# Running sums in quarters, and another order of stores, gathers and tail weights in a mixture-of-experts kernel

**Profiler page.** One profiled execution on the slowest core, in us unless ns is written; L12 is line 12 of the kernel. 1 busy time (PEld: TensorE's weight loads), 2 busy tenths in 40 slices (PEclk: granted clock), 3 DMA queues, 4 the chain that ended last, 5 costly groups with the idle time before them and its releaser, 6 DMA issues.

```text
span 1437.7 us, 16244 instructions; the slowest of 8 cores (1414.9 to 1437.7 us)
## 1 busy us (share of the span) xinstructions
PE 1242.9 (86%) x4492; PEld 553.5 (38%) x4492; DVE 823.0 (57%) x1777; ACT 414.8 (29%) x654; POOL 667.5 (46%) x465
## 2 busy tenths in 40 slices
PE   4755268989998899999999999999988698999992
PEld 1214134444444444444444444444443232333330
DVE  4698756656666566645555566654343254556652
ACT  2234233323333233332233332333111122223320
POOL 0160454545555555545455544644424265645641
PEclk9976569999999999988889999999999899999997
DMA  9997176999999899998777999999959948566474
GB/s 284 324 307 249 45 249 205 186 258 232 249 225 251 221 233 253 241 235 231 200 199 218 241 210 245 227 241 253 257 131 278 348 76 298 79 185 183 51 210 126
DMA packets 58008, 313.88 MB, mean 218 GB/s; under 512 B 17392, under 2 KB 17776, under 8 KB 47408
## 3 DMA queue, kind: packets, MB, share of 16 engines
q0 software_dynamic: 41296, 234.42, 62.9%
q1 hardware_dynamic: 16480, 78.30, 18.9%
q10 hardware_dynamic: 144, 0.13, 0.1%
HBM read 362.21 MB, written 70.16 MB: 301 GB/s over the span
## 4 chain that ended last, share of the span: by engine, by line
DMA 35%; PE 34%; issue 9%; DVE 8%; POOL 7%; another core or an unknown queue 5%; ACT 1%; DVEq 0%; POOLq 0%; SPq 0%; ACTq 0%
PE ps L446 23%; DMA lt<-slots,rowsI 11%; DMA slots<-vals,posI 11%; DMA wsl<-WB,widx 5%; PE ps L479 3%; POOL out L1443 2%; PE accp L479 2%; DMA home<-x 2%; DMA out<-home,lt 2%; DMA tail<-WB,widx 2%; POOL slots L1352 2%; DMA out<-home,ltb 2%; PE ps L439 2%; DMA wsl<-wmod 2%
## 5 line engine op out<-in xcount | busy, mean ns | idle before, releaser
L446 PE MATMUL ps<-wsl,home 128*128 128x512 f32 x1600 | 739.7, 620 | 7.8 <-DVE home L930 4.1
L446 PEld LDWEIGHTS ps<-wsl,home 128*128 128x128 f32 x1600 | 312.0, 199 | 380.0 <-issue 380.0
L1392 POOL DMA_INDIRECT home<-h1s,lt x68 | 88.2, 1297 | 204.8 <-DMA lt<-slots,rowsI 168.5
L915 DVE SCALAR_TENSOR_TENSOR home<-gb,lt,home 128x1024 f32<-128x1024 f32 x68 | 89.3, 1313 | 158.4 <-ACT home L1193 145.7
L1373 POOL DMA_INDIRECT lt<-slots,rowsI x68 | 71.9, 1058 | 158.8 <-DMA slots<-vals,posI 107.0
L930 DVE TENSOR_TENSOR home<-ps,wsl 128x512 f32<-128x512 f32 x100 | 67.4, 688 | 93.9 <-PE ps L446 85.6
L1352 POOL DMA_INDIRECT slots<-vals,posI x64 | 74.2, 1160 | 86.8 <-DVE vals L767 42.3
L479 PE MATMUL ps<-wsl,home 128*64 128x512 f32 x384 | 93.3, 638 | 23.8 <-DMA wsl<-WB,widx 13.5
L375 PE MATMUL accp<-tail,cst 128*128 128x512 f32 x128 | 74.4, 711 | 37.9 <-issue 15.3
L1202 ACT COPY home<-ps 128x512 f32<-128x512 f32 x136 | 73.6, 587 | 89.3 <-PE ps L439 72.4
L1443 POOL DMA_INDIRECT out<-home,lt x50 | 83.0, 1661 | 26.2 <-DVE home L936 13.8
(11 more groups left out here) (169 smaller groups left out, 1366.6 us busy)
## 6 DMA issues: line engine op xcount, KB each, us to landing
wsl<-wmod SPq DMA_DIRECT2D x12, 2048.0 KB, 21.3
tail<-x SPq DMA_DIRECT2D x24, 512.0 KB
out<-tail SPq DMA_DIRECT2D x24, 512.0 KB
h1s<-tail SPq DMA_DIRECT2D x24, 512.0 KB
home<-x SPq DMA_DIRECT2D x8, 512.0 KB
h1s<-home SPq DMA_DIRECT2D x8, 512.0 KB
out<-wsl SPq DMA_DIRECT2D x6, 512.0 KB
lt<-slots,rowsI POOLq DMA_INDIRECT x68, 13.6
```

The source lines that it names most:

```text
L446: return mm(bank(j, og)[:, :], hT[:, s * D + k * 128: s * D + (k + 1) * 128], wsl[:, w * WS + k * D + og * 512: w * WS + k * D + og * 512 ...
L915: stt(Gt[:, s * D:(s + 1) * D], gb1[:], ltf[:, c:c + 1], t0[:], ALU.mult, ALU.add).then_inc(S["v_G"], 1)
L1392: eng.indirect_dma_start(out=hG[:, s * D:(s + 1) * D], out_offset=None, in_=h1s[0:tiles(j) * 128, :], in_offset=token(j), bounds_check=las ...
```

**Old kernel.**

| what | value |
|---|---|
| time, median of 3 runs | 1433.03 us (1428.29 to 1456.5) |
| profiled execution | 1439.33 us; span of its slowest core 1437.7 us, of the others 1414.9 to 1430.5 us |
| busy share of the span | TensorE 86%, VectorE 57%, GpSimd 46%, ScalarE 29% |
| 300 to 500 us: TensorE busy; granted clock; DMA share | 186.59 us; 0.96; 0.96 |
| 500 to 700 us | 198.29 us; 0.91; 0.93 |
| 700 to 900 us | 195.91 us; 0.93; 0.86 |
| 900 to 1050 us | 146.50 us; 1.00; 0.99 |
| 1100 to 1150 us (the tail begins) | 33.11 us; 0.83; 1.01 |
| 1150 to 1400 us | 234.58 us (the sum of five stretches) |
| 16 matmul instructions of 512 columns, 128 wide / 64 wide in pairs | 7.03 us (L446) / 3.65 us (L479) |
| a pass over half a tile out of PSUM (128x512): VectorE / ScalarE | 0.69 us / 0.69 us |
| GpSimd idle ahead of the tail's first list read, at 1071.75 us | 27.11 us, ended by VectorE `widx` L905 |

**Reference program.**

```python
mod = (_silu(c) @ wmod).reshape(16, 6, 1, -1)
sa, ca, ga, sb, cb, gb = (mod[:, n] for n in (0, 1, 2, 3, 4, 5))
ga = (2 * (ga >= 0) - 1) * jnp.maximum(jnp.abs(ga), 0.25)
gb = (2 * (gb >= 0) - 1) * jnp.maximum(jnp.abs(gb), 0.25)
h = _layernorm(x) * (1 + ca) + sa
x = x + ga * causal_mean(h)          # row t: the mean of rows 0 to t
h = _layernorm(x) * (1 + cb) + sb
probs = softmax(h @ gate_w.T)        # 8 experts, the 2 best are kept
comb = top_2(probs)
for e in range(8):
    out += (h @ expert_w[e].T + expert_b[e]) * comb[:, e]
x = x + gb * out
```

**Change tried.** The running sums of tiles from 8 on are made in four matmuls of 64 rows by 64 wide instead of two of 128 by 128: the triangular matrix has zeros between its two 64-row halves, and only its two blocks are used. The results lie in `accp` by quarters, so ScalarE and VectorE read them in four steps of 64x512 each. In the slots, the two stores (`put`) stand ahead of the first gather. The tail's units use the weight places in another order, beginning with the free one; its schedule is made one slot earlier, and the loads of weights stand elsewhere in the queue. The logits' last product stands between two halves of a block's product. In the front, `gather(0)` stands ahead of tile 8's `shift`, and two additions (`base`) wait for the eighth `h1`.

```diff
     def place_of(l):
-        return l % 2 if l < NU else (1, 0, 2)[(l - NU) % 3]
+        return l % 2 if l < NU else (2, 1, 0)[(l - NU) % 3]
...
+    def means(i):
+        return 2 * i if i <= LEAD else 2 * LEAD + 4 * (i - LEAD)
...
         def before(i):
             pe.wait_ge(S["v_z"], i + 1)
             if i:
-                pe.wait_ge(S["a_P"], 2 * i)
+                pe.wait_ge(S["a_P"], means(i))
+            if i >= LEAD:
+                for r in range(2):
+                    for h in range(2):
+                        ins = mm(acc[r][part[h], :], tri[i % 2][part[r], part[r]],
+                                 half(Z(i)[part[r], :], h), start=True, stop=True,
+                                 skip_group_check=True)
+                ins.then_inc(S["p_tri"], 2)
+                return
...
-        def second_half(j):
+        def second_half(j, tile=None):
...
             ins.then_inc(S["p_m0"], 1)
+            if tile is not None:
+                logits_b(tile)
...
@@ center, VectorE
+                m = C_LAST + i % 2
+                if i <= LEAD:
+                    stt(Z(i), accp[:, :], cst[:, m:m + 1], Z(i),
+                        ALU.mult, ALU.add).then_inc(S["v_z"], 1)
+                else:
+                    for r in range(2):
+                        for h in range(2):
+                            z = half(Z(i)[part[r], :], h)
+                            ins = stt(z, acc[r][part[h], :], cst[part[r], m:m + 1], z,
+                                      ALU.mult, ALU.add)
+                    ins.then_inc(S["v_z"], 1)
...
-            if s == NT + 1:
+            if s == NT:
                 n = schedule()
...
@@ mean, ScalarE
+            if i >= LEAD:
+                ac.wait_ge(S["p_tri"], 2 * i + 2)
+                for r in range(2):
+                    for h in range(2):
+                        eng.activation(half(X1(i)[part[r], :], h), acc[r][part[h], :], AF.Copy,
+                                       scale=cst[part[r], C_RECT + i:C_RECT + i + 1]
+                                       ).then_inc(S["a_P"], 1)
+                return
...
@@ base, GpSimd
-            elif i >= LEAD + 2:
+            elif i < LEAD + 2:
+                po.wait_ge(S["v_h1"], LEAD)
+            else:
                 po.wait_ge(S["v_x1"], i - 1)
...
         weights_a(0)
+        gather(0)
         shift(LEAD)
-        gather(0)
         gather(1)
...
         for s in range(LAG, LAG + NU):
-            gather(b + 2)
-            if s > NT:
-                weights_b(u + 1)
             if u >= 1:
                 put(b - 2)
                 put(b - 1)
+            gather(b + 2)
+            if s == NT + 1:
+                weights_b(u + 1)
+            elif s == NT + 2:
+                weights_a(u + 2)
+                weights_b(u + 2)
...
             slots(b + 5)
-            weights_a(u + 2)
+            if s <= NT + 1:
+                weights_a(u + 2)
+            if s == NT + 1:
+                weights_b(u + 2)
+            elif s == NT + 2:
+                weights_a(u + 3)
...
         for j in range(NF, NB):
             q = 2 * (j - NF)
-            if q:
-                if q + 2 < NTL:
-                    weights_b(load(NF + q + 2))
-            else:
-                weights_b(load(NF + 1))
-                weights_a(load(NF + 2))
+            if q == 0:
                 weights_b(load(NF + 2))
+            if q + 3 < NTL:
+                weights_a(load(NF + q + 3))
             if j + 2 < NB:
                 gather(j + 2)
+            if q + 3 < NTL:
+                weights_b(load(NF + q + 3))
             if j + 4 < NB:
                 slots(j + 4)
             if q:
                 put_unit(q - 1)
             else:
                 put(NF - 1)
-            if q + 3 < NTL:
-                weights_a(load(NF + q + 3))
-                weights_b(load(NF + q + 3))
-            put_unit(q)
             if q + 4 < NTL:
                 weights_a(load(NF + q + 4))
+                weights_b(load(NF + q + 4))
+            put_unit(q)
```

More of the change, by code:

```diff
@@ L185, in build_nc @@
     rowsI = sb("rowsI", [128, NB], I32)
-    ev = sb("ev", [128, 3 + NL])
+    ev = sb("ev", [128, 2 + NL])
     tb = sb("tb", [128, NTB])
@@ L488, in unit @@
             if q == 0:
-                pe.wait_ge(S["a_P"], 2 * NT)
+                pe.wait_ge(S["a_P"], means(NT))
                 pe.wait_ge(S["v_z"], NT)
@@ L573, in tensor_program @@
             turn(b + 2, min(s + 1, NT))
-            if s < NT:
-                logits_b(s)
-            second_half(b + 1)
+            second_half(b + 1, s if s < NT else None)
         for j in range(NF, NB):
@@ L595, in init @@
             eng.memset(ev[:], -1.0).then_inc(S["v_ini"], 1)
+            eng.memset(eq[:, 0:1], 0.0).then_inc(S["v_ini"], 1)
             ve.wait_ge(S["d_const"], 16)
@@ L656, in center @@
             if i:
-                ve.wait_ge(S["a_P"], 2 * i)
+                ve.wait_ge(S["a_P"], means(i))
                 ve.wait_ge(S["v_c"], i)
-                stt(Z(i), accp[:, :], cst[:, C_LAST + i % 2:C_LAST + i % 2 + 1], Z(i),
-                    ALU.mult, ALU.add).then_inc(S["v_z"], 1)
+                m = C_LAST + i % 2
[9 more added lines that the diff above has]
+                    ins.then_inc(S["v_z"], 1)
         def weigh(i):
             ve.wait_ge(S["v_b"], 4)
-            ve.wait_ge(S["a_P"], 2 * (i + 1))
+            ve.wait_ge(S["a_P"], means(i + 1))
             tt(X1(i), X1(i), abc[:], ALU.mult).then_inc(S["v_m"], 1)
@@ L729, in place_group @@
             ve.wait_ge(S["p_rg"], g + 1)
-            ve.wait_ge(S["v_ini"], 6)
+            ve.wait_ge(S["v_ini"], 7)
             ve.wait_ge(S["d_vals"], 16)
@@ L839, in choose @@
             else:
-                ve.wait_ge(S["v_ini"], 8)
+                ve.wait_ge(S["v_ini"], 9)
             if u:
@@ L876, in schedule @@
             ts(rows[:], cst[:, C_RB:C_RB + NTB], rb[:, 0:1], None, ALU.add).then_inc(sem, 1)
-            evm = ev[:, 3 + NU:3 + NL]
+            evm = ev[:, 2 + NU:2 + NL]
             eng.memset(evm, 0.0).then_inc(sem, 1)
@@ L900, in schedule @@
             eng.tensor_copy(rowsI[:, NF:NB], rows[:]).then_inc(sem, 1)
-            tt(eq[:], evm, ev[:, NU:NL], ALU.is_equal).then_inc(sem, 1)
+            tt(eq[:, 1:NTL], evm[:, 1:NTL], ev[:, NU:NL - 1], ALU.is_equal).then_inc(sem, 1)
             ts(tw[:], evm, 128.0, cst[:, C_P:C_P + 1], ALU.mult, ALU.add).then_inc(sem, 1)
```

**Outcome.** Change in run time: -1.2%.

| | before | after |
|---|---|---|
| time, median of 20 runs each | 1435.3 us | 1415.42 us |
| ratio | | 0.9875, 95% interval 0.9854 to 0.9896 |
| profiled execution | 1439.33 us | 1416.09 us |
| its cores, fastest to slowest | 1414.9 to 1437.7 us | 1373.6 to 1414.2 us |
| mean of its eight cores | 1423.0 us | 1392.2 us |

The change gains 1.25%, 18 us, where 42 were forecast; the time lies inside the range given. In the profiled executions the mean core gained 31 us, the slowest 23.5 (1437.7 to 1414.2).

What follows compares the result with a forecast made beforehand. The prediction took TensorE as the slots' limit, with GpSimd's queue making the remaining stops. Slots' stops 16, quarters 12, tail 12 and front 2 sum to 42 us: 1433 less 42 is 1391 us, range 1366 to 1425.

Steps and rivals of the forecast that it cites:

- The slots' stops: In the slots, stores ahead of the gather fit its 11.12 us wait; shift moves up, saving 16 of 22.9 us of flip waits.
- The quarters: Tile sums as four side-by-side matmuls take some 1 us, not 1.96; 22 us over 24 tiles, counted as 12 after costs.
- the strongest way to the other side: Slots: transfers turn saved time into weight waits, VectorE and ScalarE delay sums; about 1455 us; over 2% slower given 0.04.
- a lower clock: With the quarters, a lower granted clock may take back some of their 22 us; part of the cut to 12 us.
- The tail: In the tail, schedule a slot earlier and first unit in the free place cut TensorE's weight waits (13.5 and 6.7 us): 12 us.
- The front: In the front, gather 0 no longer stands behind a 2.35 us shift: 2 us.

**Why the prediction was wrong.**

It forecast 42 us; 18 were measured (0.9875), and 26 on another chip (0.9817). The direction was right, the size wrong, and the chance of 0.32 that it gave to a change within 2% is what came.

**The main cause.** The work that the quarters take off TensorE gave no time, because TensorE then waited longer for transfers (or, with the gather left in its old place, for GpSimd's shift). The forecast had counted 12 us in the tail and 30 in all the rest (stops in the slots, quarters, front). The tail's new order alone gave 13 us (0.9909), and the whole change without it 12 us (0.9918), so the missing gain is in the rest. On one chip the whole change measured 0.9817, and the same kernel with each tile's sums in two full matmuls again 0.9778 (intervals 0.9747 to 0.9887 and 0.9692 to 0.9863). In those two kernels' profiles, on the four cores that had no stretch of lower clock in either (0.81, below), the slots took 841.7 us either way: with the quarters TensorE was busy 7.8 us less and idle 7.7 us more. The waits are for gathered rows and for weights, 31.0 and 5.9 us a core in the changed kernel's first profile, against none and 1.1 before. With the slots' weights not loaded, and every issue in the changed order, no core waited for a gather in the slots, and they took 819.6 us instead of 876.4 (on another chip).

**The slots' stops, counted as 16 us.** This step took it that stores put ahead of a slot's first gather would fill the gather's wait for its list and cost nothing. The row that it read names TensorE's turn (L439) as what ended the 11.12 us, but the turn that the kernel makes this gather wait for was the one at 858.52, long done; over the slots the list ended 168.5 us of such waits, as the step had it. The flips' wait did fall as counted, by 16.4 us on core 7 (22.9 to 6.5) and 18 as a mean of the cores. What the step left out is what the gather meets behind the stores. On core 7 the stores' stops for the finished block grew from 4.3 to 120.3 us, and the gather stood behind them. On the cores where it went out no later than before, the rows took 19 to 26 us from issue to turn in the slots that waited, where 18.5 us had been enough at the shortest before; and TensorE came to the turn some 2 us earlier in the slot (18.2 instead of 20.3 us after the start of the sums). With the gather put back in front the turns' wait was gone and the flips waited 32 to 42 us a core. Part of the 16 us may still have come: with the quarters undone, the rest of the change measured 0.9797, the tail's part alone 0.9909 on the same chip, but their intervals overlap.

**The quarters, counted as 12 us.** This is the term that failed. The mechanism in TensorE was right: four matmuls of 64 rows by 64 wide run side by side, 1.09 against 1.96 us for a tile, and from its start to that of the next instruction 1.02 against 1.80. Over the 21 tiles in the slots that is 16 us of work. The step that failed is to count this work as time. With the gather left in its old place, on one chip, the flips waited 37.7 us a core with the quarters and 20.8 without, and the ratio was 0.9888 instead of 0.9909. What the prediction named as the strongest way to the other side, transfers that turn each saved microsecond into a wait, is what happened to the quarters. The other half of that rival didn't show: VectorE's added steps (1.7 us more per tile, 3.0 against 1.28, where 1.4 were counted) cost nothing that can be seen, as the kernel with the sums in two and only VectorE's step cut in four took 0.9790 against 0.9778. ScalarE's part couldn't be judged. The Trainium skill, page "TensorE: Matmul & The Clock Gate", section "Part 3: Packing small matmuls — row/col tiling", says that several small matmuls run at the same time in one array; the 1.09 us agree.

**The clock.** The forecast allowed for a lower clock with the quarters. The mean in the slots rose instead, from 0.956 to 0.972. Two things are in it. In the profiled execution before, six cores had nearly 160 us in the slots at 0.81 (on core 7 from 605 to 763 us, TensorE busy all the time), in the one after none; the kernel with the sums in two matmuls again had them on four cores in one execution and on none in another (on another chip), so this is not shown to be the change's work. It makes the slots' gain look larger, 12 us for the mean core against 6 on the two cores without it. And the new stops lower it: after a wait of 6.17 us for a gather the granted clock was 0.60 for 7.4 us, and a turn and eight matmul instructions took 7.58 us where the next slot took 4.69.

**The tail, counted as 12 us.** The first unit's weights now load under the last products of the slots. The stage gave more than counted, 24 us for the mean core and 16 for core 7, from whose rows the sum was worked out. But the sum left out the stores behind the last unit, which took back 5.1 us of the mean core's gain (19.3 to 24.4) and 6.7 of core 7's (21.87 to 28.54). That the 13 us measured for the tail alone come so near to 12 is in part luck, as the two misses cancel. With the faster tail the last five stores stand in a row, each started after the one before it had landed. The last four on core 7, from GpSimd's timeline after:

```profile
1381.67 1.43 POOL L1491 DMA_INDIRECT out<-home,ltb  x1 [13.47 <-DMA out<-home,lt]
1387.32 1.41 POOL L1491 DMA_INDIRECT out<-home,lt  x1 [4.21 <-DMA out<-home,ltb]
1392.97 1.41 POOL L1491 DMA_INDIRECT out<-home,ltb  x1 [4.24 <-DMA out<-home,lt]
1398.46 1.41 POOL L1491 DMA_INDIRECT out<-home,lt  x1 [4.08 <-DMA out<-home,ltb]
```

**The front, counted as 2 us.** It gave none: 200.2 us before and after. The quarters may have taken it back: with the sums in two the front was 2.8 us shorter than with quarters on one chip (194.4 against 197.2) and 2.4 on another (196.5 against 198.9), each from single executions.

**The slowest core.** The sum was made for one core, and the time is that of the slowest. Cores gained from 13.5 us (core 6, 1427.7 to 1414.2) to 46 us (core 0, 1430.5 to 1384.1). Core 6 gained 8 us in the tail (311.0 to 302.8), core 2 gained 31 (308.5 to 277.3). Core 6's tail moved 182 GB/s against 172 on core 2, which fits more loads of weights; that this is the reason was not tried.

What stays open: how much of the new waits is the order among the transfers and how much their bytes. The order alone was not enough for a wait once the weights were gone, and with the gather in front another wait came up in its place, but no run took away half the bytes or put the gathers on a queue of their own. Page "DMA: Bandwidth & Descriptors" of the Trainium skill, section "Queues, rings and completion order", says that an engine takes the descriptors of one ring in their order and goes round between queues packet by packet. By that, a gather in GpSimd's one queue comes after the stores and weights issued ahead of it. The 19 to 26 us from issue to turn agree, but no run here separates it from the load of the engines.

**What to carry to other kernels.**

When an engine that is 96% busy (852.0 of 888.6 us) shares its slots with transfers at a share of 0.92 to 0.95, work taken from the engine is worth only what the transfers can follow: ask what the stage takes with the engine's work unchanged and the bytes gone, and the other way round, before adding terms up. A reordering in a queue that waits in order moves the stop to whatever now comes last; check each moved instruction against the new times of its inputs, not the old ones, and a moved transfer against what is now ahead of it. Before a difference in busy time is called work, multiply each by its granted clock: of 30 us here only some 15 were work. And work out a sum for the slowest core with its drain at the end, since what the mean core gains may not be measured.

**What the runs showed of the hardware.**

- Four float32 matmuls of 64 rows by 64 wide over 512 columns took 1.09 us together, against 1.96 us for two of 128 by 128 over the same data.
- VectorE's time for a step didn't depend on its partitions: one addition took 0.688 us for 64x512 (L971) and 0.686 us for 128x512 (L952). So the four quarters of the sums cost 3.0 us (0.75 each) against 1.28 us for 128x1024 in one.
- A stop of 6.17 us in TensorE was followed by 7.4 us at a granted clock of 0.60, which made the stop 2.9 us longer than it looked.
- A granted clock of 0.81 stood for nearly 160 us on two neighbouring cores at the same time, in some executions and not in others of the same kernel (on other chips). On core 7 of the kernel before, TensorE was busy 158.00 of 158.00 us in it.
- The same kernel differs by chip by more than the change brought: the changed kernel took 1415.4 us as a median in the first runs and 1379.4 us on another chip, and the kernel before 1435.3 and 1413.7 us.
